# One front phase for convolution and attention, with the norm folded into the projection and expert weights loaded behind the images

## The diff under test

Convolution and attention become one block (`front_phase`) without a meeting of the engines between them, and its loops are unrolled. All image data are loaded first, to memory of their own (it is overlaid on the places of later weights), and the expert weights behind them, straight to their final place, where the low part overwrites them. Their division moves: 2 experts' high parts are made in the last rounds of the convolution, the others, and all low parts on DVE, in the attention rounds. `norm` is gone: the raw rows, with mean and deviation as two further columns, are transposed and projected; a column-sum row of the weights takes the mean off inside the product, and `rstd` multiplies key and value on ACT and the scores on DVE. The exponential over the first logits is placed ahead of `norm_route`. The `keep_busy` products ahead of the attention go. The host lays `x`, `wgu` and `down` out by partition.

```diff
-        conv_phase(...)
-            attention_phase(...)
+            front_phase(...)
             routing_phase(...)
-        expert_phase(nc, eye, rows, out, wa_hi, wa_lo, wb_hi, wb_lo, wd, idx_map, tile_exp, switch, scattered)
+        expert_phase(nc, eye, rows, out, wa_hi, wb_hi, w_lo, wd, idx_map, tile_exp, switch, scattered)
...
+DOWN_AT = {3: (0,), 4: (1, 2), 5: (3, 4), 6: (5, 6), 7: (7,)}
...
 SP:
+                load_rows(1)
+                for q in range(3, QUADS):
+                    load_turned(q)
+                    load_rows(q - 1)
+                load_rows(last)
+                sp.dma_start(eye[:], ident).then_inc(tables_in, 16)
+                for dst, src in tables:
+                    sp.dma_start(dst, src).then_inc(tables_in, 16)
+                for e in range(EXPERTS):
+                    load_weights(e)
...
+                sp.wait_ge(w2_done, made(last))
+                for e in range(EXPERTS):
+                    sp.dma_start(wd[:, e, 1, :].bitcast(F32), down[:, e, :]).then_inc(down_in, 16)
...
 PE:
-                keep_busy(ps_ra, 8)
-                turn(0, 0)
-                pe.wait_ge(bias_row, 1)
-                keep_busy(ps_ra, 5)
+                for q in range(3, QUADS):
+                    in_product(q)
+                    lowpass_product(q - 1)
+                    out_product(q - 2)
+                lowpass_product(last)
+                out_product(last - 1)
+                turn(0)
+                out_product(last)
+                project(0)
+                turn(1)
                 for n in range(QUADS + LAG_OUT):
-                    if n < QUADS:
-                        project(*turned(0, n))
                     if n + 1 < QUADS:
-                        turn(*turned(0, n + 1))
+                        project(n + 1)
+                    if n + 2 < QUADS:
+                        turn(n + 2)
...
 ACT:
+                for q in range(3, QUADS):
+                    gelu(q)
+                    magnitude(q - 1)
+                    if q > 5:
+                        split(q - 6)
...
                 for n in range(QUADS + LAG_OUT):
                     if n < QUADS:
-                        copy_key_value(*turned(0, n))
+                        exponential(n)
                     if n + 1 < QUADS:
-                        out_of_psum(*turned(0, n + 1))
+                        copy_key_value(n + 1)
+                    if n + 2 < QUADS:
+                        out_of_psum(n + 2)
...
+                    if n < EXPERTS - 3:
+                        split(3 + n)
+                    if n == 3:
+                        act.wait_ge(down_in, 16 * EXPERTS)
+                    for e in DOWN_AT.get(n, ()):
+                        split_down(e)
...
 DVE:
-                        norm(i + 1, s)
-                        scores(i, s)
-                        residual(i - 1 + s, 1 - s)
-                        weights(i, s)
+                split(0)
+                for n in range(QUADS):
+                    scores(n)
+                    if n:
+                        residual(n - 1)
+                    weights(n)
+                    if n + 1 < EXPERTS:
+                        split(n + 1)
+                    if 2 < n:
+                        split_down(n - 3)
...
+                def split(e):
+                    dve.wait_ge(hi_done, e + 1)
+                    nc.vector.tensor_tensor(wb_lo[:, e, :], wb_lo[:, e, :].bitcast(F32), wb_hi[:, e, :].bitcast(F32), ALU.subtract)
+                    if e > 4:
+                        nc.vector.tensor_tensor(wa_lo[:, e, :], wa_lo[:, e, :].bitcast(F32), wa_hi[:, e, :].bitcast(F32),
+                                                ALU.subtract)
...
-                    for h in range(2):
-                        t = slice(2 * h, 2 * h + 2)
-                        both = ps_q[:, s, h, 0:2 * QW].rearrange("p (t c) -> p t c", t=2)
-                        ins = nc.vector.tensor_tensor(
-                            prod[:, t], both[:, :, 0:C].rearrange("p t (h d) -> p t h d", h=HEADS),
-                            bcast(kk[:, s, t, :], 2, HEADS), ALU.mult)
+                    for t in range(QT):
+                        ins = nc.vector.scalar_tensor_tensor(
+                            out=prod[:, t], in0=ps_q[:, s, t // 2, (t % 2) * QW:(t % 2) * QW + C].rearrange("p (h d) -> p h d", h=HEADS),
+                            scalar=rstd[:, bass.ds(QT * q + t, 1)], in1=bcast(kk[:, s, t, :], 1, HEADS), op0=ALU.mult, op1=ALU.mult)
...
 POOL:
+                for q in range(QUADS - 1):
+                    in_deviation(q)
+                    if q > 4:
+                        split(q - 5)
```

More of the change, by code:

```diff
@@ L30 @@
 CB = C - P
+XC = C + 2
 HEADS, HD = 12, 16
@@ L103, in program @@
         switch = keep("switch", [P, TILES_MAX], I32)
-        xs = keep("xs", [P, TILES, C])
+        xs = keep("xs", [P, TILES, XC])
         shift, rstd = keep("shift", [P, TILES]), keep("rstd", [P, TILES])
         lg = keep("lg", [P, TILES, EXPERTS])
-        wqa, wqb = keep("wqa", [P, QW]), keep("wqb", [CB + 1, QW])
+        wqa, wqb = keep("wqa", [P, QW]), keep("wqb", [CB + 2, QW])
         gate_w = keep("gate_w", [P, 6 * EXPERTS])
         cos_t, sin_t = keep("cos_t", [P, QT, 24]), keep("sin_t", [P, QT, 24])
[L113 to L119, removed]
+        tables = [(gate_w[:], gate)] + [(dst[:, 2 * h:2 * h + 2, :], src.rearrange("(h p) d -> p h d", p=P))
+                                        for dst, src in ((cos_t, cos), (sin_t, sin)) for h in range(2)]
         scattered = [whole.enter_context(nc.semaphore(f"scattered{s}")) for s in range(SR)]
@@ L505, in transposes, with front_phase @@
-def transposes(nc, src, eye, bank_a, bank_b):
-    for t in range(QT):
-        nc.tensor.transpose(bank_a[:, bass.ts(t, P)], src[:, t, 0:P], eye[:])
-        ins = nc.tensor.transpose(bank_b[0:CB, bass.ts(t, P)], src[:, t, P:C], eye[:])
-    return ins
-def attention_phase(nc, xs, shift, rstd, eye, wqa, wqb, cos_t, sin_t, gate_w, rows, row_tiles, wd, down_in, lg, choice, desc_table, out, wa_hi):
-    pr, desc = choice[0], choice[5]
-    with ExitStack() as stack:
-        a = Scope(nc, stack, "attn")
-        xn, xr = a.sb("xn", [P, RING, QT, C]), a.sb("xr", [P, RING, QT, C])
-        xa, xb = a.sb("xa", [P, RING, QT * P]), a.sb("xb", [CB + 1, RING, QT * P])
+def front_phase(nc, early, xs, shift, rstd, eye, wa_hi, wb_hi, w_lo, wd, wqa, wqb, cos_t, sin_t, gate_w, lg, choice, rows, row_tiles,
+                x, xT, w1, w2, lowpass, wgu, down, ytab, ident, wqkv, tables, desc_table, out):
+    pr, desc = choice[0], choice[5]
+    wa_lo, wb_lo = w_lo[:, :, 0, :], w_lo[:, :, 1, :]
+    last = QUADS - 1
+    with ExitStack() as stack:
+        a = Scope(nc, stack, "front")
+        w1a, w1b, w2s, lp, g, g_hi, g_lo, yt, yt_hl, lp_hi, lp_lo, w2_hi, w2_lo, xta, xtb = (v[:] for v in early)
+        y_bias, half = a.sb("y_bias", [P, 1]), a.sb("half", [P, 1])
+        sel = a.sb("sel", [P, CB + 1])
+        xr = a.sb("xr", [P, RING, QT, C])
+        xa, xb = a.sb("xa", [P, RING, QT * P]), a.sb("xb", [CB + 2, RING, QT * P])
@@ L561, in attention_phase @@
         out_tiles = out[0:TOKENS, :].rearrange("(t p) c -> p t c", p=P)
-        last = QUADS // RING - 1
         with nc.Block() as block:
@@ L579, in store @@
                     sp.wait_ge(res_done, made(q))
-                    sp.dma_start(out_tiles[:, bass.ts(q, QT), :], xs[:, bass.ts(q, QT), :]).then_inc(base_out[s], 16)
-                with sp.Fori(0, QUADS // RING) as i:
-                    for s in range(RING):
-                        store(i, s)
+                    sp.dma_start(out_tiles[:, bass.ts(q, QT), :], xs[:, bass.ts(q, QT), 0:C]).then_inc(base_out[s], 16)
                 sp.wait_ge(stored, 16)
@@ new lines, in lowpass_product @@
+                def lowpass_product(q):
+                    s = q % RING
+                    pe.wait_ge(g_lo_done, made(q))
+                    pe.wait_ge(abs_done, freed(q))
+                    for h in range(2):
+                        hi, lo = (v[:, s, h].rearrange("p m d -> p (m d)") for v in (g_hi, g_lo))
+                        nc.tensor.matmul(ps_f[:, s, 0:SEQ], hi, lp_hi[:, h, :], start=(h == 0), stop=False)
+                        nc.tensor.matmul(ps_f[:, s, 0:SEQ], hi, lp_lo[:, h, :], start=False, stop=False)
+                        ins = nc.tensor.matmul(ps_f[:, s, 0:SEQ], lo, lp_hi[:, h, :], start=False, stop=(h == 1))
+                    ins.then_inc(fft_done, 1)
@@ new lines, in out_product @@
+                def out_product(q):
+                    s = q % RING
+                    pe.wait_ge(yt_lo_done, made(q))
+                    pe.wait_ge(added, freed(q))
+                    for m in range(2):
+                        for h in range(2):
+                            at = ps_c[:, s, m, h * C:(h + 1) * C]
+                            both = yt_hl[:, s, m, bass.ts(h, P)]
+                            nc.tensor.matmul(at, both, w2_hi, start=True, stop=False)
```

(216 more changed lines are left out.)

599 lines of the change are left out of this document (184 added, 415 removed).

## What the kernel has to compute

```python
# 1: convolution block
h = gelu(x @ W1.T + b1)                 # 192 -> 48
h = fft_low(h)                          # a linear low-pass over the 256 positions of an image, then abs
x = x + h @ W2.T + b2
# 2: attention; each token attends over its own 12 heads, with one key and one value per token
t = x + attn(layernorm(x), Wq, bq, Wk, bk, Wv, bv)
# 3: mixture of experts; 8 experts of 192 -> 384 -> 192, the best 2 for each token
n = layernorm(t)
p = softmax(n @ gate_w.T); choose 2; weights p1, p2 over (p1 + p2 + 1e-8)
out = t + sum over the 2 chosen: p * ((silu(n @ gate_e) * (n @ up_e)) @ down_e)
```

## Baseline

| | |
|---|---|
| time, median of 3 | 443.9 us (442.26 to 444.21) |
| profiled execution, its own time | 445.19 us |
| its span | 443.4 us |
| mean granted TensorE clock | 0.864 |
| busy PE / DVE / ACT / POOL | 357.6 / 276.6 / 217.4 / 276.1 us |

### One profiled run, no edit

One profiled execution on the slowest core, in us unless ns is written; L12 is line 12 of the kernel. 1 busy time (PEld: TensorE's weight loads), 2 busy tenths in 40 slices (PEclk: granted clock), 3 DMA queues, 4 the chain that ended last, 5 costly groups with the idle time before them and its releaser, 6 DMA issues.

```text
span 443.4 us, 8897 instructions
## 1 busy us (share of the span) xinstructions
PE 357.6 (81%) x2163; PEld 342.0 (77%) x2164; DVE 276.6 (62%) x747; ACT 217.4 (49%) x518; POOL 276.1 (62%) x301
## 2 busy tenths in 40 slices
PE   4686724776867461598999999999999999999990
PEld 4686724665766451487999999999999999999990
DVE  2276786489766567992656565656565656566650
ACT  2464632414643430682555555555555555555550
POOL 0255775486786502004578888888888888888763
PEclk9786876995998555556999999999999999999996
DMA  6979791002243253002244444444444444444442
GB/s 193 268 213 269 172 276 53 0 2 83 83 131 120 84 167 77 0 0 63 46 74 77 71 77 69 80 66 79 67 77 69 75 74 72 75 72 77 74 49 27
DMA packets 45814, 41.03 MB, mean 93 GB/s; under 512 B 14041, under 2 KB 39868, under 8 KB 45788
## 3 DMA queue, kind: packets, MB, share of 16 engines
q0 software_dynamic: 13824, 16.98, 23.5%
q1 hardware_dynamic: 31964, 23.77, 19.5%
HBM read 25.75 MB, written 14.98 MB: 92 GB/s over the span
## 4 chain that ended last, share of the span: by engine, by line
PE 51%; DMA 1%; POOLq 0%; issue 0%; POOL 0%; ACT 0%; DVE 0%; SPq 0%; ACTq 0%; DVEq 0%
PE moe_ps_y L1198 9%; PE moe_ps_h L1184 5%; PE moe_ps_gt L1173 3%; PE moe_ps_u L1173 3%; PE moe_ps_gt L1177 3%; PE moe_ps_gt L1174 3%; PE moe_ps_gt L1176 3%; PE moe_ps_u L1174 3%; PE moe_ps_gt L1175 3%; PE moe_ps_y L1200 3%; PE moe_ps_u L1177 3%; PE moe_ps_u L1175 3%; PE moe_ps_u L1176 3%; PE moe_ps_x L1164 2%; PE moe_ps_x L1165 2%; PE moe_ps_y L1197 2%
## 5 line engine op out<-in xcount | busy, mean ns | idle before, releaser
L1137 POOL DMA_INDIRECT out<-moe_y,idx_map x71 | 113.0, 1591 | 29.3 <-issue 20.1
L1129 POOL DMA_INDIRECT moe_xt<-rows,idx_map x71 | 69.8, 984 | 57.2 <-POOLq L958 30.8
L1281 ACT ACTIVATE moe_yy<-moe_ps_y,moe_xt 128x384 f32<-128x384 f32 x71 | 41.3, 582 | 71.1 <-PE moe_ps_y L1198 71.1
L1198 PE MATMUL moe_ps_y<-wd,moe_h_hi 128*128 x213 | 70.1, 353 | 0.6 <-DVE moe_h_lo L1344 0.6
L1352 DVE TENSOR_TENSOR moe_y<-moe_yy 128x192 f32<-128x192 f32 x71 | 25.5, 360 | 56.5 <-ACT moe_yy L1281 56.5
L1261 ACT ACTIVATE moe_x_hi<-moe_ps_x 128x256 fp32r<-128x256 f32 x71 | 27.4, 386 | 33.8 <-PE moe_ps_x L1165 33.7
L1344 DVE TENSOR_TENSOR moe_h_lo<-moe_ps_h,moe_h_hi 128x384 fp32r<-128x384 f32 x71 | 39.6, 558 | 2.7 <-ACT moe_h_hi L1273 0.5
L1198 PEld LDWEIGHTS moe_ps_y<-wd,moe_h_hi 128*128 128x128 f32 x213 | 40.2, 189 | 1.2 <-issue 1.2
L1328 DVE TENSOR_TENSOR moe_x_lo<-moe_ps_x,moe_x_hi 128x128 fp32r<-128x128 f32 x71 | 20.7, 292 | 30.8 <-ACT moe_x_hi L1261 30.8
L1338 DVE TENSOR_TENSOR moe_hid<-moe_ps_u,moe_sg 128x384 f32<-128x384 f32 x71 | 38.9, 548 | 0.0
L1200 PE MATMUL moe_ps_y<-wd,moe_h_lo 128*128 x142 | 35.6, 251 | 0.0
(11 more groups left out here) (214 smaller groups left out, 1023.1 us busy)
## 6 DMA issues: line engine op xcount, KB each, us to landing
xs<-in_x SPq DMA_DIRECT2D x8, 384.0 KB, 6.3
conv_stage<-in_wgu SPq DMA_DIRECT2D x8, 384.0 KB, 4.2
conv_stage<-in_wgu SPq DMA_DIRECT2D x16, 192.0 KB, 4.9
rows<-attn_xr SPq DMA_DIRECT2D x8, 384.0 KB, 2.7
out<-xs SPq DMA_DIRECT2D x8, 384.0 KB, 3.2
wd<-in_down SPq DMA_DIRECT2D x8, 288.0 KB, 4.4
conv_xta<-in_xT SPq DMA_DIRECT2D x8, 256.0 KB, 4.6
moe_xt<-rows,idx_map POOLq DMA_INDIRECT x71, 2.8
```

Source lines behind the costliest of these rows:

```text
L1129: nc.gpsimd.indirect_dma_start(xt[:, slot, :], None, rows.ap(), bass.IndirectOffsetOnAxis(ap=idx_map[:, j, 0:1], axis=0)).then_inc(gathere ...
L1137: nc.gpsimd.indirect_dma_start(out, bass.IndirectOffsetOnAxis(ap=idx_map[:, j, 1:2], axis=0), y[:, j % YR, :], None, compute_op=ALU.add).t ...
L1198: ins = nc.tensor.matmul(both, hi, halves, start=(k == 0), stop=(k == 2))
L1281: nc.scalar.activation(yy[:, s].rearrange("p h c -> p (h c)"), ps_y[:, s, 0:2 * C], ACT.Copy, scale=xt[:, slot, bass.ds(GC + e, 1)]).then_ ...
```

## Forecast, written ahead of the run

Loads were taken to bound the convolution, and DVE once the weights come behind the images. From 443.9 us, 25 off before the first score product, 1 added in the attention, 1 off in the tail: 419 us, range 407 to 432.

## Timing with the edit

The kernel now needs 4.3% less time.

The kernel after the change takes 424.38 us (median of 4, 423.89 to 425.61) against 443.64 us of the kernel before beside it. The ratio is 0.9574, with a 95% interval of 0.9544 to 0.9605: faster by about 19 us. The profiled execution took 423.89 us, its span is 421.9 us (before: 445.19 and 443.4). The trace after shows the fastest execution of its four and the trace before one slower than the four timed beside the change, so times read from the two traces differ by some 2 us more than the 19 us.

What follows compares the result with a forecast made beforehand.

Steps and rivals of the forecast that it cites:

- its gain up to the first score product: Convolution and joint together: first score product at 58 us instead of 83.6, 25 us earlier.
- its loss in the attention: Attention groups: DVE takes on 18 us of work for 15, entered as +1 us in the sum.
- The convolution was bound by its loads, and frees itself: Convolution: with weights loaded behind the images, DVE bounds it; end at 54 to 57 us instead of near 70.
- The joint: From convolution to attention: norm, divisions, transposes and projection run under the last convolution groups; first score product at 58 us.
- The attention was to stay as it was, within 4 us: First to last score product, 58.5 us before: DVE swaps norm for subtractions, ACT has room; no change expected within 4 us.
- the credit side: DVE in the attention: the norm goes, 15.0 us; the wait for the key, 14.7 us, should also shorten.
- the debit side: DVE in the attention: 8.1 us of second-half subtractions, three gate/up, five down, some 3 us for score products: 18 us.
- The tail: After the attention's groups: the earlier exponential gains 1 to 2 us, entered as 1 in the sum.
- The strongest way to a slower kernel: Divisions queue in each group's chain on DVE and ACT: 32 us more against 25 gained, 451 us; slower overall given 0.06.

## Looking back

### Why the prediction was right in its sum, and where a term was mis-sized

The prediction was 419 us with 407 to 432, and 424.38 us was measured. The main cause of the outcome: the attention begins 28.9 us earlier (first score product at 54.7 us instead of 83.6), as the convolution's last statistics begin 16.1 us earlier and the way from there to the first score product takes 4.6 us instead of 17.4; the attention's groups, bound by DVE, give 7.5 us back. That the sum came within 5.4 us of the measured time is in part luck: its gain up to the first score product was 3.9 us too small, its loss in the attention 6.5 us too small, and the two errors offset each other in part.

**The convolution was bound by its loads, and frees itself.** The loads were named rightly, what freed them only in part. The convolution was forecast to end at 54 to 57 us; its last statistics begin at 50.1 us instead of 66.2. With weights between the images and the old host layout, the kernel took 437.66 us (ratio to before 0.9841 against 0.9574), and the statistics began at 61.5 us. With the order alone put back it took 428.93 us (0.9625), which the intervals don't separate from the change. The prediction put it all on the order and didn't name the layout, which between these two runs was worth some 9 us, clear of the noise: pieces of 768 bytes for the image rows and 3 KB for the weights moved 275 GB/s where pieces of 3 and 6 KB moved 332. The Trainium skill (DMA: Bandwidth & Descriptors, Specifications) gives 512 bytes as the least size for line rate; here pieces above that still gained from length, and the measurement decides. The 5 to 5.5 us that the prediction allowed for each of the 8 groups of the convolution was too long: from 20 us on DVE is busy for 26.9 of 30 us, and its groups follow at 4.06 us (low parts of two groups at 31.51 and 35.57 us). That DVE alone now bounds the convolution, as forecast, is not shown: TensorE is busy for 26.3 of the same 30 us.

**The joint.** Right, with a larger size: 25 us were forecast up to the first score product and 28.9 came. With TensorE made to wait at the joint for the last statistics of the convolution, the kernel took 432.92 us, 7 to 8.5 us more: TensorE idles for 3.39 us there, and its projection then runs at a granted clock of 0.50, 1.01 us for two products instead of 0.57. The clock was at 0.50 ahead of the joint with and without that wait; without it the clock came back in the midst of the first projection, near 48.5 us, with it only near 59 us. At the first score product this run was 9.0 us later and the one with the old order and layout 10.8; if the two add up, which no run with both shows, they are 19.8 of the 28.9. The rest was not isolated; it may lie with what else stood there: subtractions within the convolution's groups, loads that waited for small rings of buffers, loops that are now unrolled, the norm and the rounding of down weights ahead of the first group.

**The attention was to stay as it was, within 4 us.** This step failed: 65.5 us from the first to the last group instead of 58.0. Its mechanism, the trade of subtractions against the norm on DVE, was right, its bill was not. On the credit side stood 15.0 us for the norm, but in this stretch the norm took 8.6, since three groups' norms ran ahead of it. On the debit side stood some 15 us of subtractions and 3 of score products; they took 19.0 and 2.6 more. The wait for the key did shrink as forecast, from 8.2 to 2.2 us in this stretch, but 3.8 us of waits for ACT's rounding of down weights came in. The subtractions cost more because POOL works beside them: one of 128x768 takes 0.95 us on DVE alone and 2.56 beside a subtraction of POOL's. With POOL's subtractions left out, none of DVE's takes longer than 1.59 us, and the stretch is 62.3 us. The Trainium skill (SBUF — State Buffer, Who interferes with whom) says that a VectorE instruction with two SBUF inputs contends with a GpSimd instruction that reads SBUF, and that the order of issue decides which of the two is held up. The trace agrees: POOL's began at 68.47 us and took 1.80 us, DVE's began at 68.53 us and ended 0.82 us after POOL's. With all of DVE's subtractions left out, the stretch is 53.9 us and the kernel takes 411.53 us, so the division on DVE, with the waits that go with it, is more than the whole of the loss. It was not seen that DVE would then be full: with the norm's work put back on DVE the kernel took 434.7 us, 8 to 10 us more for 11.2 us of work.

**The tail.** 1 to 2 us were forecast for the earlier exponential. Nothing came: from the last group of score products to routing it took 25.1 us before and 25.5 after. DVE's chain of choices ends 24.7 us after that group, as before (24.8), and the last copy of logits on ACT, which ended 23.6 us after it before, now ends after 25.2 us and is the last step of the phase.

**The strongest way to a slower kernel**, divisions in line with each group at 4 us a group, came about in part: the attention lost 7.5 us over all groups instead of 32. The subtractions on DVE do stand in line, 19.0 us of them, but the norm that went and the shorter wait for the key pay for part, and ACT's rounding by itself delays nothing: it is still there in the 53.9 us without DVE's subtractions.

### What to carry to other kernels

Work that waits for data can be moved behind all data that the next stage needs, but it lands on some engine later: bill that stage with the trace's own window, and count only what the old work cost inside that window. Two engines that share the reading of memory don't halve the work when both subtract at once; look for instructions of one shape with two durations. A joint between phases is worth its whole chain, and that chain takes longer where TensorE runs it at the lower clock.

### What the runs showed of the hardware

One DVE subtraction of 128x768 took 0.95 us alone, 1.59 us beside POOL's value products and 2.56 us beside POOL's subtraction, and the waiting is part of the instruction's own duration: it counts as busy time of DVE. In the kernel after, the loads moved 416 GB/s from 32 to 43 us, where almost only expert weights in pieces of 6 KB were left, against 290 GB/s while the images were among them (12 to 30 us).
